# A four-layer graph network: where VectorE's additions of a group stand in a slot of the edge pass

### What is the reference?

```python
xl = (x @ Wl + bl).reshape(n, HEADS, C)          # n = 6250, HEADS = 4, C = 32
xr = (x @ Wr + br).reshape(n, HEADS, C)
ee = (eattr @ We).reshape(-1, HEADS, C)
msg = xl[src_a] + xr[dst_a] + ee
score = jnp.einsum('ehc,hc->eh', jax.nn.leaky_relu(msg, NEG_SLOPE), att)
smax = jax.ops.segment_max(score, dst_a, num_segments=n)
ex = jnp.exp(score - smax[dst_a])
denom = jax.ops.segment_sum(ex, dst_a, num_segments=n)
alpha = ex / (denom[dst_a] + 1e-16)
out = jax.ops.segment_sum(alpha[:, :, None] * xl[src_a], dst_a, num_segments=n)
```

### Which lines change?

`add` is cut in two: the load of the four tile numbers goes to the head of the slot, and each of the four additions becomes a call of its own. They stand behind `new`, behind `heads`, before `weigh` and before `share`; before, all four stood together between `weigh` (or `carries`) and `share`. The waits of the first addition go with it. `rescale` moves from before `weigh` to behind `new`, ahead of the first addition. What is computed, and the order of the additions, stays.

```diff
-                def add(it, q):
+                def tiles_of(it, q):
+
+                    v.load(regs, g.T[0:1, bass.ds((it * GR + q) * GS, GS)])
+                    return [v.snap(r, min_val=0, max_val=NT - 1) for r in regs]
+
+                def add(it, q, T, k):
                     G, j = it * GR + q, q % GR
-                    v.load(regs, g.T[0:1, bass.ds(G * GS, GS)])
-                    T = [v.snap(r, min_val=0, max_val=NT - 1) for r in regs]
-                    v.wait_ge(s_o, G + 1)
-                    if j % WG == 0:
-                        v.wait_ge(s_rs, 2 * (it * 2 + q // WG + 1))
-                    for k in range(GS):
-
-                        wait(v, s_out, G * GS + k)
-                        to = g.out[:, bass.ds(T[k] * FX, FX)]
-                        v.tensor_tensor(to, to, ops[j % 2][k // 2][:, (k % 2) * FX:(k % 2 + 1) * FX], ALU.add
-                                        ).then_inc(s_out, 1)
+                    if k == 0:
+                        v.wait_ge(s_o, G + 1)
+                        if j % WG == 0:
+                            v.wait_ge(s_rs, 2 * (it * 2 + q // WG + 1))
+                    wait(v, s_out, G * GS + k)
+                    to = g.out[:, bass.ds(T[k] * FX, FX)]
+                    v.tensor_tensor(to, to, ops[j % 2][k // 2][:, (k % 2) * FX:(k % 2 + 1) * FX], ALU.add
+                                    ).then_inc(s_out, 1)
...
                 def slot(it, q):
                     w, b, on = window(it, q)
+                    adds = has(it, q, TAKE)
+                    if adds:
+                        T = tiles_of(it, q - TAKE)
                     if has(it, q, 0):
                         new(it, q)
+                    if on and q % WG == 6:
+                        rescale(w)
+                    if adds:
+                        add(it, q - TAKE, T, 0)
                     if has(it, q, 1):
                         heads(it, q - 1) if q else heads(it - 1, GR - 1)
+                    if adds:
+                        add(it, q - TAKE, T, 1)
                     if has(it, q, 0):
                         leaky(it, q)
...
-                    if on and q % WG == 6:
-                        rescale(w)
+                    if adds:
+                        add(it, q - TAKE, T, 2)
                     if has(it, q, 0):
                         weigh(it, q)
                     if on and q % WG == 2:
                         carries(w, b)
-                    if has(it, q, TAKE):
-                        add(it, q - TAKE)
+                    if adds:
+                        add(it, q - TAKE, T, 3)
                     if has(it, q, LAG):
                         share(it, q - LAG)
```

### Where does the old version spend its time?

One profiled execution on the slowest core, in us unless ns is written; L12 is line 12 of the kernel. 1 busy time (PEld: TensorE's weight loads), 2 busy tenths in 40 slices (PEclk: granted clock), 3 DMA queues, 4 the chain that ended last, 5 costly groups with the idle time before them and its releaser, 6 DMA issues. The chain is left out here.

```text
span 4524.2 us, 88060 instructions
## 1 busy us (share of the span) xinstructions
PE 3305.3 (73%) x18318; PEld 2434.3 (54%) x18319; DVE 3286.8 (73%) x10385; ACT 1847.2 (41%) x4701; POOL 2688.7 (59%) x2677
## 2 busy tenths in 40 slices
PE   0477777777776888885999499976776777777763
PEld 0366666666662444442555266655665676666651
DVE  5788888888887888883333322247888888888878
ACT  1255555555552444440000000034555565555632
POOL 2477777777753777777777100017766666666724
PEclk9966555555657988987999799987899989899976
DMA  6577777777763323324998556534444444444430
GB/s 122 164 253 245 243 256 247 240 255 250 242 211 107 96 92 99 98 79 86 195 199 176 156 171 221 179 105 114 115 114 116 111 115 117 112 115 113 117 79 29
DMA packets 822147, 695.81 MB, mean 154 GB/s; under 512 B 538544, under 2 KB 717732, under 8 KB 808430
## 3 DMA queue, kind: packets, MB, share of 16 engines
q1 hardware_dynamic: 616106, 464.03, 35.4%
q0 software_dynamic: 97584, 175.68, 14.2%
q10 hardware_dynamic: 108180, 53.55, 4.7%
HBM read 510.64 MB, written 108.55 MB: 137 GB/s over the span
## 5 line engine op out<-in xcount | busy, mean ns | idle before, releaser
L2362 POOL DMA_INDIRECT ring<-xl_rows,idx x880 | 898.6, 1021 | 890.6 <-DVE idx L2555 513.9
L435 POOL DMA_INDIRECT ringa<-x_sign_pos,idxa x880 | 868.6, 987 | 302.9 <-issue 294.6
L987 POOL DMA_INDIRECT edge_counts<-edge_cnt,places x832 | 823.1, 989 | 360.1 <-issue 270.6
L2500 PE MATMUL zps<-xr,hotT 128*128 x2640 | 350.9, 238 | 326.4 <-DVE z L2574 275.7
L520 PE MATMUL sela<-hota,endsa 128*128 128x128 f32 x1760 | 400.0, 398 | 132.9 <-ACT endsa L461 114.1
L2500 PEld LDWEIGHTS zps<-xr,hotT 128*128 128x128 bf16 x2640 | 251.5, 106 | 415.7 <-issue 387.8
L1905 PE MATMUL pss<-x3s,mats 128*128 128x385 bf16 x2401 | 405.6, 330 | 82.6 <-DVE rests L1947 46.6
L2502 PE MATMUL zps<-We,eaT 128*128 128x128 f32 x1760 | 440.9, 337 | 0.0
L520 PEld LDWEIGHTS sela<-hota,endsa 128*128 128x128 f32 x1760 | 343.0, 290 | 150.7 <-issue 91.7
L2048 PE MATMUL psd<-x3d,matd 128*128 128x384 bf16 x2401 | 393.2, 328 | 35.3 <-DVE x3d L2079 35.3
L2696 DVE TENSOR_TENSOR out<-out,ops 128x200 f32 x880 | 317.4, 361 | 131.6 <-issue 18.6
(11 more groups left out here) (388 smaller groups left out, 6191.6 us busy)
## 6 DMA issues: line engine op xcount, KB each, us to landing
edge_counts<-zeroa SPq DMA_DIRECT2D x55, 1568.0 KB
matd<-edge_counts SPq DMA_DIRECT2D x12, 6272.0 KB
keyb<-edge_keys SPq DMA_DIRECT2D x50, 1216.0 KB
reseta<-resets SPq DMA_DIRECT2D x110, 512.0 KB
dstba<-dst_in_tile_bf ACTq DMA_DIRECT2D x112, 256.0 KB
dstb<-dst_in_tile_bf SPq DMA_DIRECT2D x110, 256.0 KB
eaT<-in_eaT SPq DMA_DIRECT2D x880, 32.0 KB
ringa<-x_sign_pos,idxa POOLq DMA_INDIRECT x880
```

Of the source, the lines that this page charges most:

```text
L435: p.indirect_dma_start(out=ring[:, k, :], out_offset=None, in_=table, in_offset=bass.IndirectOffsetOnAxis(ap=idx[:, k:k + 1], axis=0)).the ...
L987: p.indirect_dma_start(out=g.M.rearrange("d s -> (d s)").unsqueeze(1), out_offset=bass.IndirectOffsetOnAxis(ap=g.place[:, c:c + 1], axis=0 ...
L2362: p.indirect_dma_start(out=ring[:, q % GR, k, :], out_offset=None, in_=g.xl_rows[0:N, :], in_offset=bass.IndirectOffsetOnAxis(ap=idx[:, (q ...
L2500: t.matmul(zk, hotT[:, q % NH, k * P:(k + 1) * P], g.xr3[:, bass.ds(T[k] * (3 * F) + i * F, F)], start=i == 0, stop=False)
```

### How fast was the old version?

| | |
|---|---|
| median of three runs | 4530.9 us (4527.6 to 4533.41) |
| the profiled execution | 4525.98 us, its span 4524.2 us |
| PE busy | 3305.3 us (73%) |
| DVE (VectorE) busy | 3286.8 us (73%) |
| POOL (GpSimd) busy | 2688.7 us (59%) |
| ACT (ScalarE) busy | 1847.2 us (41%) |
| the additions, L2696 DVE, x880 | 317.4 us busy, mean 361 ns, 131.6 us idle before them |
| the gathers, L2362 POOL, x880 | 898.6 us busy, mean 1021 ns, 890.6 us idle before them |

### What happened to the run time?

The edit hardly moved the run time (+0.28%).

The kernel after took 4542.99 us (median; 4531.65 to 4549.9), the one before 4528.67 us beside it: a ratio of 1.0028, 95% interval 1.002 to 1.0037. It became slightly slower. The profiled execution after has a span of 4536.1 us, before 4524.2 us.

The account below looks back on a forecast made before the run. VectorE paced the joined pass at 5.88 us a group, with GpSimd next at 5.2, some 5.3 with jitter. Saving 0.55 us for about 205 groups, some 110 us, gave 4420 us, between 4390 and 4465 in 8 of 10 cases.

Parts of the forecast that it names:

- VectorE needs 5.1 us a group after the change: In the joined pass, VectorE's need per group of four gathers was to fall from 5.88 us by 0.8.
- The gaps between dependent additions: On VectorE, a group's four additions wait for each other: 1.79 us from the first to the share; spreading saves 0.7.
- the overlap of 0.09 us: On VectorE, an operation starts 0.60 us after a 0.69 us share that it doesn't wait for.
- the price of 0.27 us for an addition: A VectorE addition of 0.36 us placed between two unrelated operations was to cost 0.27 us, four 1.1 us.
- GpSimd comes next, at 5.2 us: Without its 90.4 us of waits for the share in 800, GpSimd's gathers were to need 5.2 us a group.
- the forecast 110: Gain expected in the joined pass: 0.55 us for each of about 205 groups, some 110 us.
- some 5.3: Expected us per group in the joined pass: GpSimd's 5.2 plus what jitter leaves.
- TensorE's product is asked for earlier, which VectorE's lead covers: In window slots, a few tenths of a microsecond, two or three times in eight groups, mostly covered by lead over GpSimd.
- The counter-case of the forecast: First addition finds the product unfinished every slot, load delays new z: 0.2 us a group more, 4575 us; slower 0.04.

### Why the gain did not come and a small loss did

The kernel after took 4543.0 us and the one before 4528.7 us, 0.28% slower, where 4420 us, in a range of 4390 to 4465, was forecast, and a slower kernel had a chance of 0.04. Waits and times per group below are for 800 us of the pass, between 3300 and 4100 us; a group is four gathers. `eaT` are the edges' attributes, which SyncE fetches in four transfers a group.

| kernel | time, us | us a group | SyncE waits, us | SyncE's own us a group |
|---|---|---|---|---|
| before | 4528.7 | 5.89 | 18.0 | 5.76 |
| after | 4543.0 | 6.00 | 29.9 | 5.78 |
| after, all four additions late | 4505.3 | 5.77 | 3.1 | 5.74 |
| the same, the first addition early | 4563.7 | 6.04 | 34.8 | 5.78 |
| before, one more issue on SyncE | 4676.8 | 6.68 | 0 | 6.68 |
| before, one eaT transfer for four | 4527.7 | 5.88 | 309.5 | 3.61 |
| after, one eaT transfer for four | 4450.7 | 5.41 | 255.4 | 3.69 |

The last column is (800 - waits) divided by the groups in the 800 us.

**The main cause.** SyncE's queue needs 5.76 us a group to issue six or seven DMAs and two register loads, and that is only 0.13 us less than the 5.89 us at which VectorE paced the pass. Whatever VectorE saves beyond 0.13 us cannot show. With four of SyncE's transfers made into one, of as many bytes but other edges' attributes, the changed kernel took 4450.7 us, 92 us less, while the same in the kernel before changed nothing (ratio 0.9997). The other way round, one more transfer issued on SyncE in the kernel before, with the same bytes in all, cost 152 us. The single transfer reads other rows of DRAM as well, and no run parts that from the fewer issues.

**VectorE needs 5.1 us a group after the change: right.** Without its waits for the product it uses (800 - 119.0) / 133.25 = 5.11 us. The gaps between dependent additions, the overlap of 0.09 us and the price of 0.27 us for an addition were read correctly.

**GpSimd comes next, at 5.2 us: the step that failed.** The forecast took GpSimd for the next limit behind VectorE and gave SyncE no term. GpSimd's own need was right: with SyncE relieved it waited 34.6 us for VectorE's `share`, so (800 - 34.6) / 147.75 = 5.18 us. But the second engine was not GpSimd, it was SyncE, whose DMA issues do not count as busy time. The timeline of SyncE before has the rows that were needed: 4.93 us from one pair of val transfers to the next with no wait in it, 5.49 in every second slot, the window's four transfers and the turn of the loop on top. With that floor the sum is 0.13 x 220 = 29 us of gain, 4500 us. With the additions kept late the kernel took 4505.3, but that is no test of the floor: VectorE waited for no engine there and used up the 5.77 us a group itself. With SyncE relieved the change was worth 79 us against the kernel before, not the forecast 110: a group took 5.41 us for some 5.3, and VectorE still stood 47.1 us at the product.

The Trainium skill, Perfetto Trace Analysis, section What "DMA-bound" means, lists this case: the issuing engine's sequencer track is solid DMA slices, and that time is descriptor generation, not data movement. The trace agrees in the main: the DMA engines were 0.45 busy in this stretch while SyncE's queue waited 18 us of 800. It is not solid issues, though: of those 4.93 us they fill 3.30, and the two gaps with register loads the rest. The Trainium skill, DMA: Bandwidth & Descriptors, section Issuing engines are not separate DMA queues, calls the time to initiate a DMA usually small relative to the DMA itself; the profile has no duration of these transfers to compare, but the time to issue them, 2.44 us for four in each group, is the largest part of the 5.76 us that capped the gain.

**TensorE's product is asked for earlier, which VectorE's lead covers: wrong too, and the reason for the loss.** The forecast had a few tenths of a microsecond, two or three times in eight groups. The first addition stands 0.6 us behind the start of `new`, and VectorE stood 119.0 us at it, 0.89 us a group. The runs show its cost by the place of the additions alone. With all four behind the window's pieces the kernel took 4505.3 us, although VectorE had lost most of its saving there (two additions in a row, a gap of 0.42 us at the register load): it needed 5.77 us a group for 5.11, and yet the kernel after, with the 5.11, took 38 us more. With just the first addition put back behind `new` the time rose from 4505.3 to 4563.7 us; some 22 of these 58 us may be a dependent gap on VectorE that this edit opened again, and the waits for the product account for the rest.

How the waits come to cost more than VectorE saved is read from the traces and was not taken apart. In the kernel after, VectorE's waits have two sources. 75 us are in the slots behind a window's pieces, which TensorE waits for in order (for the carries 37.1 us, before the change 18.1) before it makes the next product. The other 44.0 us are nine waits, one in sixteen slots; in eight of them, the ones whose beginning lies in the stretch, TensorE had stood 3.4 to 5.8 us for `eaT` just before, some 13 us after SyncE's queue passed the turn of its loop. SyncE in turn waits for the product to free a val buffer (25.4 us), and having no slack it cannot catch up. In the kernel with just the first addition early, on the other hand, TensorE never waited for `eaT`: there VectorE's waits slowed the pass without SyncE. So the early addition is shown as a cause of loss, and SyncE's part in it is not.

The loss is in two parts. From the first gather to the last the pass takes 1281.1 us after and 1274.4 before, 6.7 more; from the last gather to the last addition, where the additions of the last 14 slots still wait for their products, 78.2 and 69.9, 8.3 more. With the additions late these are 1255.5 and 65.9 us. The rows of the four ends, the kernel after first:

```profile
L2362 POOL DMA_INDIRECT ring<-xl_rows,idx x880: 938/944/2532, 3026.2 to 4307.3; - x176
L2698 DVE TENSOR_TENSOR out<-out,ops x880: 328/353/365, 3114.5 to 4385.5; 128x200 f32 x176
```

The kernel before:

```profile
L2362 POOL DMA_INDIRECT ring<-xl_rows,idx x880: 938/944/2579, 3027.3 to 4301.7; - x176
L2696 DVE TENSOR_TENSOR out<-out,ops x880: 332/361/365, 3117.5 to 4371.6; 128x200 f32 x176
```

They read: shortest, median and longest in ns, first and last start in us.

**The counter-case of the forecast** (4575 us, the product unfinished in every slot and the load delaying `new`) had the right wait but not the right slots: the product is late in the slots behind a window's pieces and once in sixteen slots behind a late `eaT`, not in every slot, and the load at the head costs at most 0.18 us as long as `share` stands before it.

**TensorE's clock stays open as a part of the loss.** It was 0.91 before, 0.86 after, 0.97 with the additions late and 0.88 with only the first one early. TensorE's timeline after has this behind a wait for the carries, and a plain product behind it:

```profile
3610.89 1.01 PE L2535 MATMUL win<-ones,carry 1*128 1x1 f32 x4 [2.43 <-DVE carry L2636]
3611.83 3.04 PE L2513 MATMUL ops<-val,hot 128*128 128x200 f32 x8
...
3636.90 1.52 PE L2513 MATMUL ops<-val,hot 128*128 128x200 f32 x8
```

After 2.43 us of idling the product took 3.04 us, twice the 1.52 of the later one, as between the levels of 1.2 and 2.4 GHz. A slower product lengthens every wait named here. For the missing gain it can't be the main cause: a faster TensorE could at best take away SyncE's waits, 29.9 us in 800, and leave SyncE's own 5.78 us a group, where 5.3 was forecast. With one eaT transfer for four the clock rose too, to 0.94, so that run alone does not say it. For the loss the clock is not excluded: the kernel with only the first addition early was slower than the kernel after (4563.7 us for 4543.0) at a higher clock (0.88 for 0.86), but less the 22 us of VectorE's own gap the two are level, and no run held the clock fixed.

### What carries over to other kernels?

Before crediting a saving on the busiest engine, work out the period of every other queue, those that only issue DMAs included: time from one iteration's first issue to the next, less the waits in it. The gain ends at the second longest period at the latest. When spreading dependent operations between others, place each no earlier than its producer's result is surely there, above all the first, since an in-order engine that stands at it also delays all that others need from behind it.

### What did the runs show of the hardware that was not expected?

- A DMA issue on SyncE's queue cost 0.80 us where a 128-partition transfer was cut into two halves (1.66 us for three, 0.86 for two), though the bytes stayed.
- One transfer of four tiles took 0.63 us of SyncE's time where four took 2.44, for the same bytes.
- A register load on VectorE behind `share` (0.69 us long) left 0.60 to 0.78 us from start to start; behind an addition of 0.36 us it left an idle gap of 0.42 us before `new`.
